# Rings of inputs and padded contexts in an attention and expert kernel, first weights in three transfers, and the late loop in another order

**Profile.** One profiled execution on the slowest core, in us unless ns is written; L12 is line 12 of the kernel. 1 busy time (PEld: TensorE's weight loads), 2 busy tenths in 40 slices (PEclk: granted clock), 3 DMA queues, 4 the chain that ended last, 5 costly groups with the idle time before them and its releaser, 6 DMA issues. The chain is left out here.

```text
span 908.2 us, 15023 instructions
## 1 busy us (share of the span) xinstructions
PE 722.3 (80%) x4264; PEld 588.1 (65%) x4264; DVE 532.8 (59%) x1291; ACT 460.9 (51%) x900; POOL 519.4 (57%) x512
## 2 busy tenths in 40 slices
PE   5578888888321899999999999988988989999710
PEld 2336455455220798998888888877777878888600
DVE  3445555546331667667667767767776777666510
ACT  3323333333100566776676666666676666666410
POOL 2004454544573668888887666667766676666510
PEclk9786767767655799999999999999999999999855
DMA  7867877876605789999999999999999999999538
GB/s 201 263 194 171 190 186 181 174 164 205 184 12 156 218 204 259 264 250 247 256 244 257 283 287 252 275 277 256 260 266 267 261 265 253 260 260 259 85 79 160
DMA packets 90931, 199.41 MB, mean 220 GB/s; under 512 B 25697, under 2 KB 25825, under 8 KB 90850
## 3 DMA queue, kind: packets, MB, share of 16 engines
q1 hardware_dynamic: 57202, 124.78, 47.7%
q0 software_dynamic: 33648, 73.68, 38.5%
HBM read 150.31 MB, written 51.77 MB: 223 GB/s over the span
## 5 line engine op out<-in xcount | busy, mean ns | idle before, releaser
L1195 PE MATMUL bank<-xh,w1h 128*128 128x256 f32 (+7 forms) x768 | 228.9, 298 | 5.5 <-DVE h L873 2.8
L1197 PE MATMUL bank<-xh,w1l 128*128 128x256 f32 (+7 forms) x768 | 221.2, 288 | 0.0
L1196 PE MATMUL bank<-xl,w1h 128*128 128x256 f32 (+7 forms) x768 | 221.1, 288 | 0.0
L569 POOL DMA_INDIRECT list_table<-token,slot x112 | 107.9, 963 | 162.6 <-DVE token L745 132.5
L586 POOL DMA_INDIRECT xg<-normed_tokens,list x145 | 155.1, 1070 | 64.8 <-issue 51.0
L1195 PEld LDWEIGHTS bank<-xh,w1h 128*128 128x128 f32 x768 | 147.6, 192 | 8.6 <-issue 7.4
L610 POOL DMA_INDIRECT out_rows<-ys,list x73 | 118.3, 1620 | 60.9 <-ACT ys L1019 44.7
L610 POOL DMA_INDIRECT second_sum<-ys,list x71 | 114.7, 1616 | 63.7 <-ACT ys L1019 41.0
L1196 PEld LDWEIGHTS bank<-xl,w1h 128*128 128x128 f32 x768 | 147.8, 192 | 0.1
L1197 PEld LDWEIGHTS bank<-xh,w1l 128*128 128x128 f32 x768 | 147.4, 192 | 0.0
L889 DVE TENSOR_TENSOR xl<-bank,xh 128x448 fp32r<-128x448 f32 (+3 forms) x145 | 84.2, 616 | 97.9 <-ACT xh L1027 67.0
(11 more groups left out here) (202 smaller groups left out, 1153.5 us busy)
## 6 DMA issues: line engine op xcount, KB each, us to landing
raw<-in_w SPq DMA_DIRECT2D x65, 768.0 KB
raw<-in_w2a SPq DMA_DIRECT2D x65, 256.0 KB
ctxT_s<-in_ctxT SPq DMA_DIRECT2D x16, 750.0 KB
ctx_s<-in_ctx SPq DMA_DIRECT2D x16, 750.0 KB
raw<-in_w2b SPq DMA_DIRECT2D x65, 128.0 KB
second_sum<-zeros SPq DMA_DIRECT2D x18, 256.0 KB
x_for_norm<-in_x SPq DMA_DIRECT2D x16, 224.0 KB
x_for_residual<-in_x SPq DMA_DIRECT2D x16, 224.0 KB
```

Source lines behind the costliest of these rows:

```text
L569: pool.indirect_dma_start(table, bass.IndirectOffsetOnAxis(ap=slot8[b.four][:, k:k + 1], axis=0), token[b.four][:, k:k + 1], None).then_in ...
L1195: pe.matmul(bank[m][:, 0:W], wh, mh, start=(c == 0), stop=False)
L1196: pe.matmul(bank[m][:, 0:W], wh, ml, start=False, stop=False)
L1197: mm = pe.matmul(bank[m][:, 0:W], wl, mh, start=False, stop=(c == DK - 1))
```

**Old kernel.**

| | before |
|---|---|
| time, median of 3 | 910.93 us (902.25 to 912.4) |
| profiled execution, its span | 909.88 us, 908.2 us |
| busy: TensorE, VectorE, ScalarE, POOL | 722.3, 532.8, 460.9, 519.4 us |
| mean granted TensorE clock | 0.873 of full speed |
| bytes moved by DMA | 199.41 MB, 90931 packets |
| window 250 to 275 us (plan): DMA share, TensorE busy | 0.05, 6.31 us |
| merge of the second sum into the output | 3584 KB, 21.0 us from issue to landing |
| SyncE's waits for the residual, 50 to 240 us | 52.3 us in 13 waits |

**Reference program.**

```python
x = x + xattn(layernorm(x), ctx, mask)     # scores = q ctx^T / sqrt(512), masked softmax, attn ctx
h = layernorm(x).reshape(-1, 512)
top_val, top_idx = top_k(softmax(h @ gate_weight.T), 8)
e = mapping[top_idx]; e[:, :4] = top_idx[:, :4]
gate, up = split(ragged_dot(h[tok], gate_up_proj.T))     # tokens sorted by expert, 192 + 192 columns
y = ragged_dot(silu(gate) * up, down_proj.T)
x = x + zeros.at[tok].add(y * top_val / sum(top_val))
```

**Modification.** x has one ring of six tiles for both of its uses, contexts have rings of three, padded from 375 to 384 rows and laid out so that each partition reads one run; masks have a ring of four; x1, xn2 and wd have rings of three. The loads go out with other waits, and the stores one slot later. The first weights of a unit come in three transfers. In the loop the list is copied aside, and the next list, weights and gather go ahead of the scatter. The merge has a row limit of 8192 rather than 4096.

```diff
 B, T, D = 16, 112, 512
-M, MC = 375, 125
-MK = M // MC
+M, MK = 375, 3
+MC = 128
+MP = MK * MC
...
+W1_PARTS = 3
+W1_PART = DK * 2 * F // W1_PARTS
+XS, CTXS, MASKS, STORED = 6, 3, 4, 3
...
-        x1 = two("x1", [T, D])
-        xn2 = two("xn2", [T, D])
-        wd = two("wd", [T, E])
...
+        over_list = sb("over_list", [P, 1], I32)
...
-        xa = two1("x_for_norm", [T, D])
-        xr = two1("x_for_residual", [T, D])
-        ctxT_s = two1("ctxT_s", [P, DK, M])
-        ctx_s = two1("ctx_s", [MC, MK, D])
-        mask_s = two1("mask_s", [T, M], U8)
+        xa = [sb1(f"x_in{i}", [T, D]) for i in range(XS)]
+        ctxT_s = [sb1(f"ctxT_s{i}", [P, DK, MP]) for i in range(CTXS)]
+        ctx_s = [sb1(f"ctx_s{i}", [MC, MK, D]) for i in range(CTXS)]
+        mask_s = [sb1(f"mask_s{i}", [T, M], U8) for i in range(MASKS)]
...
         @block.sync
         def _(sp):
             CLEAR_AT = [B - 1, B, B + 1]
-            FILL_AT = 0
-            def load_early(b):
-                split_wait(sp, xn_s, b.n - 1)
-                sp.dma_start(xa[b.par][:], x[bass.ds(b.n, 1)].rearrange("a t d -> (a t) d")).then_inc(x_in[b.par], 16)
-                split_wait(sp, score_ps, b.n - 1)
-                sp.dma_start(ctxT_s[b.par][:], ctxT[bass.ds(b.n, 1)].rearrange("a p c m -> (a p) c m")).then_inc(ctxT_in[b.par], 16)
-                split_wait(sp, madd_s, b.n - 1)
-                sp.dma_start(mask_s[b.par][:], mask[bass.ds(b.n, 1)].broadcast_to([T, M])).then_inc(mask_in[b.par], 16)
-
-            def load_late(b):
-                split_wait(sp, read_ps, b.n - 1)
-                sp.dma_start(ctx_s[b.par][:], ctx[bass.ds(b.n, 1)].rearrange("a (c p) d -> (a p) c d", p=MC)).then_inc(ctx_in[b.par], 16)
-                split_wait(sp, c_resid, (b.n - 1) * RESID)
-                sp.dma_start(xr[b.par][:], x[bass.ds(b.n, 1)].rearrange("a t d -> (a t) d")).then_inc(xr_in[b.par], 16)
+            FILL_AT = 1
+            def load_x(b):
+                wait(sp, c_resid, (b.n - XS) * RESID + 1)
+                sp.dma_start(xa[b.on(XS)][:], x[b.n]).then_inc(x_in[b.on(XS)], 16)
+
+            def load_mask(b):
+                wait(sp, madd_s, b.n - MASKS + 1)
+                sp.dma_start(mask_s[b.on(MASKS)][:], mask[b.n:b.n + 1].broadcast_to([T, M])).then_inc(mask_in[b.on(MASKS)], 16)
+
+            def load_ctxT(b):
+                wait(sp, score_ps, b.n - CTXS + 1)
+                sp.dma_start(ctxT_s[b.on(CTXS)][:], ctxT[b.n]).then_inc(ctxT_in[b.on(CTXS)], 16)
+
+            def load_ctx(b):
+                wait(sp, read_ps, b.n - CTXS + 1)
+                sp.dma_start(ctx_s[b.on(CTXS)][:], ctx[b.n]).then_inc(ctx_in[b.on(CTXS)], 16)
 
             def store(b):
-                split_wait(sp, c_resid, b.n * RESID + 1)
-                sp.dma_start(out[bass.ds(b.n * T, T), :], x1[b.par][:]).then_inc(x1_out[b.par], 16)
+                sp.wait_ge(c_resid, b.n * RESID + 1)
+                sp.dma_start(out[b.n * T:(b.n + 1) * T, :], x1[b.on(STORED)][:]).then_inc(x1_out[b.on(STORED)], 16)
 
             def store_normed(b):
-                split_wait(sp, xn2_s, b.n + 1)
-                sp.dma_start(normed[bass.ds(b.n * T, T), 0:D], xn2[b.par][:]).then_inc(xn2_out[b.par], 16)
+                sp.wait_ge(xn2_s, b.n + 1)
+                sp.dma_start(normed[b.n * T:(b.n + 1) * T, 0:D], xn2[b.on(STORED)][:]).then_inc(xn2_out[b.on(STORED)], 16)
 
             def store_weights(b):
-                split_wait(sp, c_place, b.n * PLACE + 1)
-                sp.dma_start(normed[bass.ds(b.n * T, T), D:ROW], wd[b.par][:]).then_inc(wd_out[b.par], 16)
+                sp.wait_ge(c_place, b.n * PLACE + 1)
+                sp.dma_start(normed[b.n * T:(b.n + 1) * T, D:ROW], wd[b.on(STORED)][:]).then_inc(wd_out[b.on(STORED)], 16)
...
-                batches(s, (-2, load_early), (-1, load_late))
-                if s.n == -2:
+                batches(s, (-3, load_x), (-3, load_mask), (-2, load_ctxT), (-1, load_ctx))
+                if s.n == -1:
                     sp.dma_start(gw_s[:], gwT).then_inc(const_in, 16)
                     sp.dma_start(sim_s[:], sim).then_inc(const_in, 16)
                 if s.n == FILL_AT:
                     fill(s)
-                batches(s, (2, store_normed), (4, store_weights), (1, store))
+                batches(s, (2, store), (3, store_normed), (5, store_weights))
...
             def load_list(u):
-                split_wait(sp, scattered[u.sums()], u.landed_before() if u.loop else u.landed(LISTS))
+                if u.loop:
+                    split_wait(sp, kept, u.n - STATIC)
+                    split_wait(sp, gathered[u.on(XGS)][0], u.turn_of_tile(XGS, 0) * 16)
+                else:
+                    wait(sp, scattered[u.sums()], u.landed(LISTS))
...
             def load_w1(u):
                 split_wait(sp, w1l_s, u.units_freed(RAW1))
-                sp.dma_start(raw1[u.on(RAW1)][:], w1[bass.ds(weights_of(u), 1)].rearrange("a p f -> (a p) f")
-                             ).then_inc(w1_in[u.on(RAW1)], 16)
+                e = weights_of(u)
+                for i in range(W1_PARTS):
+                    part = slice(i * W1_PART, (i + 1) * W1_PART)
+                    sp.dma_start(raw1[u.on(RAW1)][:, part], w1[bass.ds(e, 1), :, part].rearrange("a p f -> (a p) f")
+                                 ).then_inc(w1_in[u.on(RAW1)], 16)
...
+            for p in range(2):
+                nc.gpsimd.memset(pr[p][:, M:MP], 0.0).then_inc(const_pool, 1)
...
-            def next_over(u):
-                gather(u)
-                weights(u)
-
-            overs = over_loop(pool, scatter, next_over)
+            def keep_list(u):
+                split_wait(pool, scattered[u.sums()], u.landed_before())
+                nc.gpsimd.tensor_copy(over_list[:], lists[u.on(LISTS)][:, 0:1]).then_inc(kept, 1)
+
+            def scatter_over(u):
+
+                split_wait(pool, kept, u.n - STATIC + 1)
+                split_wait(pool, ys_s, u.t0 + 1)
+                pool.indirect_dma_start(second, bass.IndirectOffsetOnAxis(ap=over_list[:], axis=0),
+                                        ys[u.on(2)][0:u.m, 0, :], None, compute_op=ALU.add).then_inc(scattered[u.sums()], 16)
+
+            overs = overs_of(pool)
+            with pool.Fori(0, overs) as g:
+                keep_list(Unit(STATIC, g))
+                gather(Unit(STATIC, g + 1))
+                scatter_over(Unit(STATIC, g))
+                weights(Unit(STATIC, g + 1))
 
             pool.wait_ge(scattered[0], SUM_TILES[0] * 16)
             split_wait(pool, scattered[1], (overs + SUM_TILES[1]) * 16)
-            pool.dma_start(out[0:TOK, :], second[0:TOK, :], accum_op=ALU.add, max_dma_last_dim=4096).then_inc(merged, 16)
+            pool.dma_start(out[0:TOK, :], second[0:TOK, :], accum_op=ALU.add, max_dma_last_dim=8192).then_inc(merged, 16)
...
                 ch = Chain(dve, c_norm, NORM, b.n)
-                dve.wait_ge(x_in[b.par], (b.turn + 1) * 16)
+                dve.wait_ge(x_in[b.on(XS)], (b.nth(XS) + 1) * 16)
                 wait(dve, xn_s, b.n)
-                yield from ch.link(v.bn_stats(st_a[:], xa[b.par][:]))
...
                 dve.wait_ge(probs_sb, b.n + 1)
                 yield from ch.link(v.reciprocal(rinv[:], rsum[b.par][:]))
                 yield from ch.link(v.tensor_scalar(rval[:], nmax[b.par][:], NEG / 2, rinv[:], ALU.is_lt, ALU.mult))
-                dve.wait_ge(xr_in[b.par], (b.turn + 1) * 16)
                 dve.wait_ge(read_ps, b.n + 1)
-                wait(dve, x1_out[b.par], b.turn * 16)
-                wait(dve, xn2_s, b.n - 1)
-                yield from ch.link(v.scalar_tensor_tensor(x1[b.par][:], bank[3][0:T, :], rval[:], xr[b.par][:], ALU.mult, ALU.add), tell=True, alone=True)
-                yield from ch.link(v.bn_stats(st_c[:], x1[b.par][:]))
+                wait(dve, x1_out[b.on(STORED)], b.nth(STORED) * 16)
+                wait(dve, xn2_s, b.n - STORED + 1)
+                yield from ch.link(v.scalar_tensor_tensor(x1[b.on(STORED)][:], bank[3][0:T, :], rval[:], xa[b.on(XS)][:], ALU.mult, ALU.add), tell=True, alone=True)
+                yield from ch.link(v.bn_stats(st_c[:], x1[b.on(STORED)][:]))
...
-                if s.n == -1:
+                if s.n == 0:
                     constants()
...
-                act.wait_ge(mask_in[b.par], (b.turn + 1) * 16)
+                act.wait_ge(mask_in[b.on(MASKS)], (b.nth(MASKS) + 1) * 16)
                 wait(act, c_score, (b.n - 1) * SCORE)
-                a.activation(madd[b.par][:], mask_s[b.par][:], ACT.Copy, scale=NEG, bias=-NEG).then_inc(madd_s, 1)
...
-                act.wait_ge(w1_in[u.on(RAW1)], (u.turn(RAW1) + 1) * 16)
...
-                    mm = pe.matmul(bank[1][0:T, 0:M], xnT[b.par][:, c, :], ctxT_s[b.par][:, c, :],
+                    mm = pe.matmul(bank[1][0:T, 0:M], xnT[b.par][:, c, :], ctxT_s[b.on(CTXS)][:, c, 0:M],
...
+                if s.n == 1:
+                    pe.wait_ge(const_pool, CONSTS)
```

(69 more changed lines are left out.)

**Outcome.** Faster: a run takes 4.9% less time than it did.

| | before | after |
|---|---|---|
| time, median of 10 runs | 906.3 us (902.25 to 912.4) | 866.64 us (855.09 to 878.79) |
| ratio after to before | | 0.9514 (95% interval 0.9465 to 0.9563) |
| span of the profiled execution | 908.2 us | 871.6 us |
| last matmul of the attention scores starts | 220.7 us | 189.6 us |
| last list write starts | 276.2 us | 253.0 us |

The change makes the kernel 4.9% faster by the ratio, which compares fast runs alone and leaves out five of the twelve runs after, the profiled one of 873.36 us among them, as slow ones; the medians of ten in the table are 39.7 us, 4.4%, apart. Differences of stages from single traces hold to a few us. By the two traces 26.2 us come ahead of the expert stage, nothing in it (558.9 us from first to last matmul before, 558.4 us after), and 9.9 us behind it.

A forecast was written before the change was run, and what follows sets the result against it. The prediction saw no engine full in the attention stage, which waits on x, and TensorE busy 191.08 of 200 us in the expert stage. Sum: 910.9 - 28 (wait) - 9 (end) = 874 us, range 852 to 895.

The forecast's parts named there:

- The attention stage loses 28 us to a wait for x: Attention stage: VectorE waits 52.5 us for x, TensorE's spread matmul 28.5 us behind it; removing the latter gains about 28 us.
- batch of about 12.5 us: Attention stage, to about 250 us: the time the prediction read for one batch in the kernel before.
- Little else comes up under it: Attention stage: the spread matmul's 28.5 us wait goes and little else replaces it, leaving about 28 us gained.
- The end, 9 us: Kernel's end: list and gather go ahead of the scatter, so the merge starts at about 872, not after 881.3: 9 us.
- The first weights in three transfers, zero give or take 10 us: Expert stage: smaller packets mean shorter waits for gathers or a lower rate; counted as zero, give or take 10 us.
- The strongest way to the other side: Attention stage held by transfers gives 5 us, smaller weight packets cost the expert stage 21 us: 918 us; slower given 0.04.

**Why the sum was right and its first cause was not.**

**The main cause of the outcome** is that the contexts are loaded to 128 partitions instead of 125. Put alone into the kernel before, the padding took it from 903.82 to 879.61 us, 24 us and 2.8%; of the padding, the 128 partitions alone gave a ratio of 0.9744 and the longer runs alone 0.9983. Everything else in the change, with the contexts left at 125 partitions, gave 2.1% (18.5 us), and some 9.9 us of that is the end by the traces. Ahead of the expert stage the two parts do not add up: by single traces its first matmul starts 23.7 us earlier with the padding alone, 17.1 us earlier with all the rest alone, and 26.2 us earlier with both. So next to the padding the rings and the new order of loads bring some 2.5 us there, which is within what single traces can tell.

**"The attention stage loses 28 us to a wait for x": right in what it saw, wrong in why.** The prediction read that VectorE waits 52.5 us for x and TensorE behind it 28.5 us, and took the removal of the second as the gain, about 28 us. The stage gained 31.1 us by the start of its last scores matmul, and 26.2 us by the first matmul of the expert stage. The step that failed is why x is late: the prediction put it down to SyncE's order of issue, with the residual of the batch before and two context loads ahead of x, and not to the speed of those loads. With the order, the waits and both loads of x left as they were and the padding alone added, the wait for x fell from 71.4 us to 7.0. The trace of the kernel before shows the delay in one load: of the x that is issued at 38.79 us, 11 of 16 parts have landed by 43.8 us, and the last five come at 49.6 to 51.6 us, right behind the context load that went ahead of it (47.9 to 49.6 us). The other way round, rings and early loads with 125 partitions also took the wait for x to 3.5 us, yet brought less in the stage (9 us by the times, 18.5 less 9.9; 17.1 us by the trace) than the padding (24 us by both): asking early hides a slow load, but the DMA engines still moved only 228 GB/s from 25 to 50 us, where the whole change moved 341. The padding was part of the change, and the prediction gave it no price. Its batch of about 12.5 us is short as well, but does not enter the sum: in the trace before, scores start every 14.3 us from the sixth batch on.

**"Little else comes up under it": wrong.** The spread matmul's wait fell by 9.5 us, not by 28.5. A batch takes 13.7 us in the steady state, hardly less than the 14.3 before; 24.7 us of the gain were made in the first five batches, ahead of the first list write at 49 us. After that VectorE stood 56.2 us in five waits ahead of one instruction. With six of seven list writes left out, a batch took 8.2 us to the end and that wait was 3.4 us. So a wait for transfers became a stall that comes with POOL's list writes. In the kernel before, slots of 14 us kept the seven writes of a batch (some 8.6 us) apart up to 226 us. In the faster kernel 14 of them run in a row five times, and each of the five stalls ends 0.3 to 2.7 us behind such a row. The kernel before has its first 14 in a row from 226.5 to 243.9 us, and a stall of 11.7 us that ends at 246.4. That the prediction's 28 us came out nearly right is chance: the fast start, which it had not counted, made up for what the steady state did not give.

**The end, 9 us: right.** It became 9.9 us: the merge is issued 12.4 us behind the last first-weight matmul instead of 21.4, and lands 0.7 us faster. The kernel with the padding alone, which keeps the old loop, needs 46.8 us from that matmul to its end, the changed one 36.6.

**The first weights in three transfers, zero give or take 10 us: right.** With one transfer again the kernel took 867.06 us, and the expert stage 557.6 us beside 558.4.

**The strongest way to the other side** had the attention stage held by transfers and smaller weight packets costing 21 us. Its first half was nearer to the cause than the prediction's own account: slow context loads did hold the stage. But the padding, part of the change, made them fast, and the stage gained 26.2 us and not 5. The smaller weight packets cost nothing that can be seen.

**What to carry to other kernels.**

When a consumer waits for a load, look at what stands ahead of it in the same queue, and at how those loads are cut, before changing the order of issue: here three rows of padding for each chunk of 125 gave 24 us by themselves, and deeper rings with a new order of loads some 9 to 17 us by themselves and hardly more on top. Price a removed wait only after asking what the engine meets next at the faster pace; the early batches, before another engine's work begins, show the pace that would be possible (7.8 us here), and the later ones what it is held to (13.7 us).

**What the runs showed of the hardware.**

A context load to 128 partitions (768 KB) is much faster than one to 125 (750 KB): from 25 to 50 us the same order of loads moved 341 GB/s at a DMA share of 0.97 with 128, and 228 GB/s at 0.71 with 125. The runs' length did not matter (2048 or 6144 bytes). The Trainium skill, page "DMA: Bandwidth & Descriptors", in the section "Why a DMA increments its semaphore by 16 and not by 1", states that a DMA runs on the largest number of engines up to 16 that divides its slowest dimension; that would be 5 of 16 for 125 and all 16 for 128. The ratios of 0.9983 and 0.9744 agree with it, and so do the landings. The trace keeps the time at which each part of a load marks its semaphore: behind the first five context loads to 125 partitions five marks come late, at 19.0 to 20.0 us for the first one, which was issued at 5.0 us; with 128 partitions sixteen come, in three runs of 2048 bytes at 12.2 to 13.7 us for the first one, issued at 4.9 us. No view prints these marks, and the engines themselves are not named in the trace.

The stall with the list writes was not expected. In the trace of after, lmax needs the last of eight matmuls (L1144); these lines, with the last of 14 list writes in a row, are from the timelines of PE, POOL and DVE:

```profile
137.57 1.62 PE L1144 MATMUL bank<-gw_s,xn2T 128*112 128x64 f32 x8 [1.95 <-issue]
```

```profile
146.24 0.96 POOL L593 DMA_INDIRECT list_table<-token,slot  x1 [0.30 <-issue]
```

```profile
149.85 0.22 DVE L740 TENSOR_REDUCE lmax<-bank 112x1 f32<-112x64 f32 x1 [11.89 <-remote]
```

The matmul ends at 139.19 us, yet VectorE goes on only at 149.85 us, 2.65 us behind the end of that write (147.20); ScalarE and SyncE start again within 0.2 us of it, on results of TensorE too. All three start as soon as they are told: the trace has TensorE's own semaphore updates for them at 149.83, 149.93 and 150.03 us. The update behind these matmuls mostly stands 0.01 us behind the recorded end; in the five stalls it stands 9.1 to 10.6 us behind it, and with one write of seven it is 0.01 us each time. So what comes late is TensorE's word that it is done, and the list writes bring that about. Whether its matmuls really ended later than recorded (their ends are modelled), and by what path the writes delay them or the updates, stays open: no run here separates it.
